# The later batch tiles turned whole, with four transposes each, and split into high and low parts behind the turn

## The edit

From tile 5 on, a tile is no longer split before it is turned. ScalarE writes the sample-major copy `emb_t`, which was made before for the store to memory, padded from 24 to 32 fields; TensorE turns that copy with four transposes of 128x128 into one bank of `misc`, right behind `turn_x2` and ahead of the third contraction of the slot; ScalarE copies the high parts out with eight copies of 24x256 (which round to fp32r), and VectorE makes the low rests with eight subtractions of 24x256 that read `misc`. Three of these stand behind product 7, two behind product 9, three behind product 10; the last one releases `gram_of`. ScalarE's `split_hi` and VectorE's `split_lo` (128x384 each) are gone for these tiles. Tiles 0 to 4 are turned as before, with the low part's rows moved from 24 to 32. `x0p` has three buffers for two, the spreads and pair sums read 56 rows for 48, and GpSimd's gathers wait for `emb_t` alone from tile 7 on.

```diff
--- before.py
+++ after.py
@@ -65,7 +65,9 @@
 GROUPS = SLOTS // GP
 NB = B // 512
 HALF = 256
-TURNED = 2 * F
+LO = 32
+TURNED = LO + F
+WHOLE = 5
 NS = len(SMALL)
 MOST = F - NS - 3
 LAST_BUT = [f for f in range(F) if f not in SMALL][MOST]
@@ -113,8 +115,9 @@
         emb = sb("emb", [TB, 2, F, D])
         parts = sb("parts", [TB, D, 64], F32R)
         rows_of = sb("rows_of", [128, HGS, 128])
-        emb_t = sb("emb_t", [TB, 2, D, F])
-        x0p = sb("x0p", [128, 2, 2, BLK], F32R)
+        emb_t = sb("emb_t", [TB, 2, D, LO])
+        by_block = sb("by_block", [128, 128])
+        x0p = sb("x0p", [128, 3, 2, BLK], F32R)
         squares = sb("squares", [128, 3, COLS])
         x1 = sb("x1", [128, 2, BLK])
         x1w = sb("x1w", [128, 2, HGS, COLS])
...
@@ -173,7 +177,7 @@
         LAST = SLOTS - 1
-        x0_rows = bass.AP(x["x0_rows"].tensor, 0, [[D * F, B], [1, D * F]])
+        x0_rows = bass.AP(x["x0_rows"].tensor, 0, [[D * LO, B], [1, D * LO]])
         def x1_bank(p):
@@ -229,6 +233,15 @@
         def sums_of(q):
             return None if q == 0 or q + 2 >= SLOTS else "late" if q in (2, 4) else "plain"
+
+        def whole_rows(e, k):
+
+            return misc[0][32 * e:32 * e + F].rearrange("p (j k g b) -> p k g j b", j=4, k=2, b=CB)[:, k]
+
+        def x0p_rows(t, e, k, part):
+
+            rows = x0p[64 * k + LO * part:64 * k + LO * part + F, t % 3].rearrange("p s c -> p (s c)")
+            return rows.rearrange("p (g j e b) -> p e g j b", g=2 * GC, e=4, b=CB)[:, e]
         block = ctx.enter_context(nc.Block())
@@ -267,6 +280,8 @@
             def store_emb_t(t):
                 sp.wait_ge(emb_t_done, t + 1)
+                if t == 0:
+                    sp.wait_ge(pads_zeroed, 2)
                 sp.dma_start(x0_rows[t * TB:(t + 1) * TB, :], emb_t[:, t % 2, :, :].rearrange("p d f -> p (d f)"))\
                   .then_inc(emb_t_stored[t % 2], 16)
...
@@ -320,7 +335,7 @@
                 pool.wait_ge(ids_in[min(t, 1)], 16)
                 if t >= 2:
-                    pool.wait_ge(lo_done, t - 1)
+                    pool.wait_ge(lo_done, min(t - 1, WHOLE))
                     pool.wait_ge(emb_t_done, t - 1)
                 for f in range(F):
                     if t < 2 and f in SMALL[:PICKS_OF[t]]:
@@ -359,12 +374,19 @@
                 for r in range(4):
                     for odd in range(2):
                         rows = pair[64 * odd:64 * odd + TURNED].rearrange("p k (j r g b) -> p r g (k j) b", r=4, g=GC, b=CB)
-                        cols = x0p[64 * (r % 2):64 * (r % 2) + TURNED, t % 2, r // 2, :]
+                        cols = x0p[64 * (r % 2):64 * (r % 2) + TURNED, t % 3, r // 2, :]
                         last = nc.scalar.activation(cols.rearrange("p (g j e b) -> p e g j b", g=GC, e=2, b=CB)[:, odd],
                                                     rows[:, r], copy)
                     if r == 1:
                         last.then_inc(half_turned, 1)
                 last.then_inc(turn_copied, 1)
+
+            def copy_whole(t):
+
+                act.wait_ge(whole_turned, t - WHOLE + 1)
+                for e in range(4):
+                    for k in range(2):
+                        nc.scalar.activation(x0p_rows(t, e, k, 0), whole_rows(e, k), copy).then_inc(whole_hi, 1)
             def square(p, c, b):
@@ -421,7 +443,7 @@
                 act.wait_ge(gathered[t % 2], gathers_of(t))
                 if t >= 2:
                     act.wait_ge(emb_t_stored[t % 2], stores_of(t - 2))
-                nc.scalar.activation(emb_t[:, t % 2, :, :], emb[:, t % 2].rearrange("p f d -> p d f"), copy).then_inc(emb_t_done, 1)
+                nc.scalar.activation(emb_t[:, t % 2, :, 0:F], emb[:, t % 2].rearrange("p f d -> p d f"), copy).then_inc(emb_t_done, 1)
             def copy_gram(q, part):
@@ -493,11 +515,12 @@
                 if sums == "plain":
                     square(p, 0, n % 2)
                 copy_x2t(q - 1)
+                if t is not None and t >= WHOLE:
+                    copy_whole(t)
                 if t is not None and t <= 4:
                     split_hi(t)
                     turn_emb(t)
                 if ahead is not None and q >= 10:
-                    split_hi(ahead)
                     turn_emb(ahead)
                 if q >= 9 and q % 8 == 1:
                     hidden1(nb, 0, n % 2)
@@ -505,9 +528,9 @@
                     hidden2(nb, n % 2)
                 if sums == "plain":
                     square(p, 1, (n + 1) % 2)
-                if t is not None:
+                if t is not None and t < WHOLE:
                     copy_turned(t)
-                else:
+                elif t is None:
                     copy_gram(q - 1, 0)
                     copy_gram(q - 1, 1)
                 if q >= 9 and q % 8 == 1:
@@ -666,7 +688,7 @@
             def split_lo(t):
                 dve.wait_ge(hi_done, t + 1)
-                nc.vector.tensor_tensor(parts[:, :, F:2 * F], emb[:, t % 2].rearrange("p f d -> p d f"),
+                nc.vector.tensor_tensor(parts[:, :, LO:LO + F], emb[:, t % 2].rearrange("p f d -> p d f"),
                                         parts[:, :, 0:F].bitcast(F32), ALU.subtract).then_inc(lo_done, 1)
             def product(q, s):
@@ -693,6 +715,14 @@
                 dve.wait_ge(x1_summed, p - 1)
                 nc.vector.tensor_tensor(x1[:, p % 2, :], x1_bank(p)[:, :], third[:, :], ALU.add).then_inc(x1_copied, 1)
+            def rest_of(t, e, k):
+
+                n = 8 * (t - WHOLE) + 2 * e + 2
+                dve.wait_ge(whole_hi, n)
+                last = nc.vector.tensor_tensor(x0p_rows(t, e, k, 1), whole_rows(e, k), x0p_rows(t, e, k, 0).bitcast(F32), ALU.subtract)
+                if e == 3 and k == 1:
+                    last.then_inc(turn_copied, 1)
+
             def sum_x1(p):
                 dve.wait_ge(x1_copied, p + 1)
                 nc.vector.tensor_reduce(sum1[:, p * BB:(p + 1) * BB], x1[:, p % 2, :].rearrange("p (g d b) -> p g b d", d=D, b=CB),
@@ -710,10 +740,11 @@
                 t = tile_turned_in(q)
                 for s in range(STEPS):
                     product(q, s)
+                    if t is not None and t >= WHOLE and s in (7, 9, 10):
+                        for i in {7: (0, 1, 2), 9: (3, 4), 10: (5, 6, 7)}[s]:
+                            rest_of(t, i // 2, i % 2)
                     if s == 3 and q > GP and q % GP == 1:
                         add_odd(q // GP - 1)
-                    if s == 3 and t is not None and t > 4:
-                        split_lo(t)
                     if s == 5 and t is not None and t <= 4:
                         split_lo(t)
                     if s == 10 and q == 0:
@@ -745,7 +776,8 @@
             for k in range(2):
                 nc.vector.memset(tables[:, 3 * k:3 * k + 3, HOTS[3 * k] * D:(HOTS[3 * k] + 1) * D], 0.0).then_inc(tables_padded, 1)
-            nc.vector.memset(parts[:, :, 2 * F:64].bitcast(F32), 0.0).then_inc(pads_zeroed, 1)
+            nc.vector.memset(parts[:, :, :].rearrange("p d (k f) -> p d k f", f=LO)[:, :, :, F:].bitcast(F32), 0.0).then_inc(pads_zeroed, 1)
+            nc.vector.memset(emb_t[:, :, :, F:], 0.0).then_inc(pads_zeroed, 1)
             nc.vector.memset(mix[:, :, :], 0.0).then_inc(pads_zeroed, 1)
             widen_ids(0)
             dve.wait_ge(places_done, 2)
...
@@ -828,6 +860,12 @@
                     last = nc.vector.tensor_copy(cols.rearrange("p (g k j e b) -> p k e g j b", g=GC, k=2, e=2, b=CB)[:, 1, odd], rows)
                 if r % 2 == 1:
                     last.then_inc(turn_helped, 1)
+            dve.wait_ge(ident_in, 16)
+            for k in range(2):
+                for half in range(2):
+                    cols = ident[:, half * 64 + k * BB:half * 64 + k * BB + BB].rearrange("p (c b r) -> p c r b", r=2, b=CB)
+                    nc.vector.tensor_copy(by_block[:, k * 64 + half * BB:k * 64 + half * BB + BB].rearrange("p (c r b) -> p c r b", r=2, b=CB), cols)\
+                        .then_inc(blocks_ordered, 1)
             for q in range(SLOTS):
                 slot(q)
             add_odd(GROUPS - 1)
@@ -850,12 +888,23 @@
                                             parts[:, 2 * j:2 * j + 2, :].rearrange("b e p -> b (e p)").bitcast(F32), order)
                 m.then_inc(turned, 1)
+            def turn_whole(t):
+
+                pe.wait_ge(emb_t_done, t + 1)
+                if t == WHOLE:
+                    pe.wait_ge(pads_zeroed, 2)
+                    pe.wait_ge(blocks_ordered, 4)
+                for j in range(4):
+                    m = nc.tensor.transpose(misc[0][:, j * 128:(j + 1) * 128], emb_t[:, t % 2, 4 * j:4 * j + 4, :].rearrange("b e f -> b (e f)"),
+                                            by_block[:, :])
+                m.then_inc(whole_turned, 1)
+
             def spread_x0(n):
                 q, f = n // FGS, n % FGS
                 for k in range(2):
                     rows = slice(64 * k, 64 * k + TURNED)
```

(35 more changed lines are left out.)

## The program it belongs to

```python
e = jnp.stack([tbl_f[ids[:, f]] for f in range(24)], axis=1)      # (2048, 24, 16)

def _cin_forward(X0, Ws):            # Ws: (24*24, 64), (24*64, 64), (24*64, 64)
    Xk, outs = X0, []
    for W in Ws:
        Wr = W.reshape(24, Xk.shape[1], W.shape[1])
        Xk = jnp.einsum('bfd,bhd,fho->bod', X0, Xk, Wr)
        outs.append(Xk.sum(axis=2))
    return jnp.concatenate(outs, axis=1)

z = _cin_forward(e, (W0, W1, W2)).reshape(2048, -1)
h = jnp.concatenate([z, dense_ctx], axis=1)
h = jnp.maximum(h @ W_top1 + b_top1, 0.0)      # 512
h = jnp.maximum(h @ W_top2 + b_top2, 0.0)      # 256
y = h @ W_top3                                 # (2048, 1)
```

## The kernel as it stood

| | us |
|---|---|
| median of 3 runs | 697.29 (697.26 to 698.9) |
| the profiled execution's own time | 696.91 |
| its span | 695.1 |
| TensorE (PE) busy | 674.3 (97%) |
| VectorE (DVE) busy | 503.3 (72%) |
| ScalarE (ACT) busy | 306.7 (44%) |
| GpSimd (POOL) busy | 392.1 (56%) |
| share of PE in the chain that ended last | 88% |
| share of DVE in it | 7% |
| share of ACT in it | 2% |

### One profiled run, no edit

How to read it: one execution, slowest core, us unless ns; L and a number is a source line. 1 busy time by engine, 2 the same in 40 slices (tenths; PEclk the granted TensorE clock), 3 DMA queues, 4 the chain that set the end, 5 groups by cost and what they waited for, 6 DMA issues and landing times.

```text
span 695.1 us, 12229 instructions
## 1 busy us (share of the span) xinstructions
PE 674.3 (97%) x4790; PEld 275.3 (40%) x4790; DVE 503.3 (72%) x519; ACT 306.7 (44%) x530; POOL 392.1 (56%) x460
## 2 busy tenths in 40 slices
PE   6789999999999999999999999999999999999997
PEld 6523233343334333344334333343334333343355
DVE  7657677868897585768887567577888568486950
ACT  0264455455445442544445452444444443433143
POOL 6774777777777777747776773737777111101000
PEclk9899999999999999999999999999999999999999
DMA  8304486766775766538675774547777663456700
GB/s 139 54 7 94 90 151 136 139 101 114 146 153 105 135 133 122 103 66 147 133 151 116 133 145 93 93 93 136 142 138 140 125 128 74 93 113 124 133 5 1
DMA packets 93971, 77.28 MB, mean 111 GB/s; under 512 B 53027, under 2 KB 62457, under 8 KB 93897
## 3 DMA queue, kind: packets, MB, share of 16 engines
q1 hardware_dynamic: 81165, 72.97, 54.1%
q0 software_dynamic: 11968, 3.09, 3.9%
q10 hardware_dynamic: 780, 0.43, 0.2%
HBM read 9.32 MB, written 3.15 MB: 18 GB/s over the span
## 4 chain that ended last, share of the span: by engine, by line
PE 88%; DVE 7%; DMA 2%; ACT 2%; issue 1%; SPq 0%; DVEq 0%; ACTq 0%
PE acc L909 47%; PE acc L880 8%; PE ring L858 5%; PE misc L928 4%; PE misc L939 3%; PE ring L957 3%; DVE prod L684 3%; PE ring L872 3%; PE misc L917 2%; PE misc L849 2%; PE ring L948 2%; PE acc L900 2%; PE ring L949 1%; DVE x1w L743 1%; PE ring L983 1%; DMA x1w<-x 1%
## 5 line engine op out<-in xcount | busy, mean ns | idle before, releaser
L684 DVE TENSOR_TENSOR prod<-ring,x1w 128x1024 f32<-128x1024 f32 x384 | 443.0, 1216 | 139.9 <-PE ring L858 125.7
L330 POOL DMA_INDIRECT emb<-in_table,idx x374 | 355.5, 951 | 154.5 <-issue 142.9
L909 PE MATMUL acc<-prod,w 128*64 128x512 f32 x1536 | 366.5, 602 | 0.8 <-DVE prod L684 0.6
L909 PEld LDWEIGHTS acc<-prod,w 128*64 128x64 f32 x1536 | 96.9, 136 | 190.5 <-issue 146.5
L376 ACT ACTIVATE squares<-ring 120x1024 f32<-120x1024 f32 (+1 forms) x75 | 76.8, 1025 | 173.7 <-PE ring L872 140.0
L880 PE MATMUL acc<-squares,w 120*64 120x512 f32 x288 | 73.8, 596 | 0.3 <-ACT squares L376 0.2
L432 ACT ACTIVATE gram<-misc 128x400 f32<-128x400 f32 x64 | 51.3, 906 | 37.9 <-PE misc L928 35.3
L312 POOL TENSOR_TENSOR halves<-x 128x256 f32<-128x256 f32 x20 | 15.3, 765 | 91.8 <-ACT x L391 47.1
L363 ACT ACTIVATE x0p<-misc 48x256 fp32r<-48x256 f32 x120 | 45.4, 379 | 10.0 <-PE misc L849 7.7
L858 PEld LDWEIGHTS ring<-x0p,wide 48*128 48x128 f32 x192 | 17.9, 183 | 77.3 <-issue 62.5
L858 PE MATMUL ring<-x0p,wide 48*128 48x512 f32 x192 | 47.8, 494 | 0.1
(11 more groups left out here) (120 smaller groups left out, 428.0 us busy)
## 6 DMA issues: line engine op xcount, KB each, us to landing
x1w<-x SPq DMA_DIRECT2D x244, 256.0 KB, 5.5
emb<-in_table,idx POOLq DMA_INDIRECT x374
x_rows<-emb_t SPq DMA_DIRECT2D x16, 192.0 KB, 2.3
diag<-x_rows SPq DMA_DIRECT2D x128, 24.0 KB
w<-in_w SPq DMA_DIRECT2D x3, 384.0 KB
wt<-in_wt SPq DMA_DIRECT2D x1, 512.0 KB
wt1a<-in_wt SPq DMA_DIRECT2D x1, 256.0 KB
tables<-in_table ACTq DMA_DIRECT2D x3, 78.1 KB
```

What stands on the lines that cost most here:

```text
L330: nc.gpsimd.indirect_dma_start(out=emb[:, t % 2, f, :], out_offset=None, in_=x["tables"][f], in_offset=bass.IndirectOffsetOnAxis(ap=idx[:, ...
L684: nc.vector.tensor_tensor(prod[:, (STEPS * q + s) % NZ, :], ring[n % 2].rearrange("p k c -> p (k c)"), x1w[:, q % 2, h, :], ALU.mult).then ...
L909: m = nc.tensor.matmul(acc[q % 2][H * k:H * k + H, :], w1[:, h * FGS + f, :], z[:, k * BLK:(k + 1) * BLK], start=s == 0, stop=s == STEPS - 1)
```

## Timing with the edit

Slower: a run takes 1.4% more time than it did.

The kernel after takes 707.49 us (median of 4 runs, 706.41 to 709.03), against 697.27 us for the kernel before in the same comparison: ratio 1.0141, 95% interval 1.011 to 1.0172. It is 1.4% slower, 10.2 us for a forecast loss of 3.5, and above the range.

A forecast was written before the change was run, and what follows sets the result against it. It took TensorE, busy 97% of the span, as the bound, with VectorE close behind. Losses of 6.7 us in slots 7, 13, 15, 21, 23 less 3.2 us kept in six others gave 3.5 us slower: 700.8 us, range 694.5 to 703.5.

The forecast's parts named there:

- the price of the five subtractions: Behind products 9 and 10, between a spread and the slot's end: five subtractions at some 0.36 us each, 1.8 us.
- the room that it saw in three slots: Slots 11, 19, 27, among six tile slots where VectorE has 2 to 5 us to spare: each keeps 0.4 to 0.6 us.
- the change saves little on TensorE: Eight transposes go (about 1.1 us), four come beside x2 (about 0.5): 0.6 us saved per tile, 6.6 us for eleven.
- the subtractions cost VectorE more than it can hide in the four ordinary slots: Slots 13, 15, 21, 23: pair sum comes 0.5 + 1.8 - 1.03 later, about 1.2 us lost in each.
- Slot 7: Slot 7: 1.2 us lost, and some 0.7 more for the reduction that VectorE also does there.
- The slots with the first layer of the top network (9, 17, 25): Slots 9, 17, 25: VectorE has 2 to 5 us to spare (4.83 behind slot 17), so each keeps 0.4 to 0.6 us.
- The rival that was named: Subtractions take nearer 0.25 us and fit VectorE's gaps, TensorE keeps its 6.6 us in most slots: 692 us; faster 0.25.
- The gathers: GpSimd's gathers, throughout the kernel: said to be off the chain, with no time put on them.

## Review

### Why the prediction was wrong

The main cause: with the change VectorE, not TensorE, sets the time from the spread of products 8 to 11 to the first pair sum of the next slot, in eight of the eleven slots that turn a tile whole (7, 11, 13, 15, 19, 21, 23, 27), and the change puts five of its eight subtractions there. With these five left out the kernel took 691.59 us, where it took 707.49 with them; the third of the other three then released the Gram products. With five such subtractions added to the kernel before, it took 704.12 us, where it took 698.21 without. The forecast was 700.8 us for 697.3 before. Two steps of it failed, the price of the five subtractions and the room that it saw in three slots.

- That the change saves little on TensorE held. The forecast was 0.6 us a tile. Without the late subtractions ten of the eleven tile slots kept 0.65 to 0.70 us.
- That the subtractions cost VectorE more than it can hide in the four ordinary slots (13, 15, 21, 23, with no layer of the top network) held in kind and was too small in size: 1.2 us each was forecast, 1.76 us measured. The forecast was 0.5 us for the transposes beside x2 and 1.8 us for the five subtractions, less 1.03 us of idle time, which is 1.27 and was called about 1.2. The missed term is the price of the five subtractions. They were put at 0.36 us each, 1.8 us together, as if they overlapped their neighbours as the products do. They started 0.43 to 0.44 us apart, and the products between them lost their overlap too, so that VectorE's work from product 8 to product 15 grew by 2.36 us, from 9.84 (10.87 less 1.03 idle) to 12.2. With 2.36 for 1.8 and the measured 0.45 for 0.5 the same sum gives 1.78. When five subtractions were added to the kernel before, such a slot lost 1.3 us; with the same five kept in the first 32 partitions, where the products' operands start too, it lost 0.5.
- The Trainium skill bears on this in "VectorE: DVE Perf Modes", section "Two Vector instructions with no wait between them": an instruction is held until every earlier Vector instruction has finished if an input or its output starts in another quadrant (group of 32 partitions) than the last one read from, or written to, the same memory (SBUF or PSUM). Here the trace agrees: subtractions of 24x256 with changing start partitions started 0.43 to 0.44 us apart, those in one quadrant 0.33.
- The step that failed outright is the one on the three slots with a second layer of the top network (11, 19, 27). The forecast was that VectorE has 2 to 5 us to spare in these and in slots 9, 17 and 25, and that each keeps 0.4 to 0.6 us. Measured in slots 11, 19 and 27: 0.66 us lost each. The low end of that room is the 2.15 us of idle time that VectorE had in the kernel before in front of product 12. These are its rows in slot 19, VectorE first and then TensorE with the eight transposes (L849) between the spread and the pair sum:

```profile
446.55 4.61 DVE L684 TENSOR_TENSOR prod<-ring,x1w 128x1024 f32<-128x1024 f32 x4 [2.15 <-PE ring L858]
```

```profile
438.58 0.50 PE L858 MATMUL ring<-x0p,wide 48*128 48x512 f32 x2
...
439.25 1.18 PE L849 MATMUL misc<-ident,parts 128*128 128x128 f32 x8
...
451.31 0.49 PE L872 MATMUL ring<-x0p,pair_sums 48*120 48x512 f32 x2
```

The eight transposes held TensorE for 1.10 us of this stretch. Once they are gone, TensorE arrives 1.10 us sooner and only about 1.05 us of that idle time is left to hide 2.36 us. The same 1.10 us was counted twice, as TensorE's gain and as VectorE's room. The timelines after of slot 19, VectorE first and then TensorE, show both: VectorE has 7.41 us idle ahead of product 8 and none behind it, and the pair sum at 459.94 waits 0.84 us.

```profile
438.92 1.28 DVE L722 TENSOR_TENSOR x0p<-misc,x0p 24x256 fp32r<-24x256 f32 x3
447.61 2.35 DVE L706 TENSOR_TENSOR prod<-ring,x1w 128x1024 f32<-128x1024 f32 x2 [7.41 <-PE ring L907]
...
455.19 9.13 DVE L706 TENSOR_TENSOR prod<-ring,x1w 128x1024 f32<-128x1024 f32 x8
```

```profile
446.99 0.50 PE L907 MATMUL ring<-x0p,wide 56*128 56x512 f32 x2
...
459.94 0.50 PE L921 MATMUL ring<-x0p,pair_sums 56*120 56x512 f32 x2 [0.84 <-DVE prod L706]
```

The stretch from the spread at 446.99 to this pair sum is 12.95 us; before it was 12.73 (438.58 to 451.31) with the eight transposes in it. Its gain is lost whole, and the 0.45 us of transposes put beside x2 come on top. When all eight subtractions stood in the 7.41 us ahead of product 8, the three slots together took 4.0 us less and kept 0.67 us each, and the kernel took 700.97 us.
- Slot 7 was put at 1.9 us lost, 1.2 and 0.7 for a reduction that VectorE also does there, and cost 2.79 us with slot 8. The reduction took 1.19 us behind product 7 and leaves no gap for the three subtractions ahead of product 8 either; without the five late ones slots 7 and 8 still lost 0.40 us.
- The slots with the first layer of the top network (9, 17, 25) kept 0.69 us each; 0.4 to 0.6 was forecast.
- The terms account for the miss: slots 9, 11, 17, 19, 25 and 27 kept 0.1 us together for 3.2 forecast (3.1), the four ordinary slots lost 0.56 more each (2.2), and slot 7 lost 0.9 more. With the 3.5 us that were forecast these 6.2 make 9.7 us, and 9.8 were measured in the slots.
- Of the two failed steps the price weighs more, by an estimate from these numbers. The forecast's sum with 2.36 us for 1.8 alone gives about 704.2 us: 0.56 more in each of slots 7, 13, 15, 21 and 23, and 0.2 in each of slots 11, 19 and 27, where 2.36 exceeds 2.15. The sum with the 1.10 us counted once alone gives about 702.7 us: slots 11, 19 and 27 then lose 0.1 each (0.45 and 1.8, less 2.15), where they were to keep 0.5. Only both together come near the measured time.
- The rival that was named, subtractions of nearer 0.25 us that fit VectorE's gaps and 692 us, did not come about: they took 0.42 us. That the kernel took 691.59 us with the five late ones left out is near that number, but by another way.
- What looks like a second cause is none. TensorE waits 5.4 us for the last subtraction ahead of the Gram products. With these moved behind the contraction of product 10 the kernel took 708.15 us; the wait went to the products and the pair sum.
- The gathers, which the forecast called off the chain, have 9% of the chain that ended last in the kernel after. That cost nothing: with the Gram products moved they have no part in it, and the loss from slot 3 on was the same 9.8 us.

### What to carry to other kernels

Where two engines alternate through a small ring, compare their chains over the same stretch after the change, not the idle time before it: the idle time that a trace shows on the second engine shrinks by whatever the first one saves there. Put small work of the second engine in a stretch in which the first has a long job of its own (VectorE was idle for 7.4 us there), since in slots 11, 19 and 27 five subtractions of 0.42 us cost 1.3 us each time behind products 9 and 10 and nothing ahead of product 8.

### What the hardware showed that was not expected

Small VectorE instructions that move from quadrant to quadrant cost more than their own length. Five subtractions of 24x256 that change start partitions made VectorE's work from product 8 to the end of product 11 7.06 us; the same five within the first 24 partitions made it 6.26 us. The whole kernel went from 704.12 to 701.09 us, each with its own runs of the kernel before (698.21 and 696.61); these times alone would not settle it, as the intervals of the two ratios overlap, but from slot 3 on the profiles show 7.26 us lost and 2.75.

The fp32 additions of 64x256 in the kernel before had a median of 423 ns. The Trainium skill, "VectorE: DVE Perf Modes", section "The TRN2 errata", has (N + 151) / 0.96 ns for an fp32 addition, which gives an estimate of 424 ns for 256 elements; the trace agrees. The subtractions, with one input in PSUM, had 420 ns with changing start partitions and 401 ns in one quadrant.

TensorE's clock at the start of the kernel differs between executions. The windows from 40 to 45 us (busy us of PE, PEld, DVE, ACT and POOL with numbers of instructions, then the granted clock) are, before, after, and in the kernel with five subtractions in one quadrant, which has the start of the kernel before:

```profile
40.00:45.00 5.00, 4.47 (x20) 1.48 (x18) 1.76 (x2) 3.11 (x4) 3.78 (x5) 1.00 0.08 7
```

```profile
40.00:45.00 5.00, 4.97 (x14) 1.26 (x12) 0.00 (x0) 0.60 (x1) 3.78 (x5) 0.62 0.07 7
```

```profile
40.00:45.00 5.00, 4.74 (x20) 1.44 (x16) 0.00 (x0) 1.08 (x2) 3.78 (x5) 0.84 0.07 7
```

The granted clock is the mean over the window of the levels 1.2 and 2.4 GHz: 1.00 is 2.4 GHz throughout, 0.62 and 0.84 are windows in part at 1.2. Ahead of them TensorE idled 1.38 us for VectorE's copies of the first tile in both kernels. The first copy of x2 came 3.06 us later than before in the kernel after and 2.32 us later in the kernel with the unchanged start. In the kernel with the Gram products moved, which has the start of the kernel after, the granted clock of this window was 1.00 and the copy came 0.30 us earlier than before. So the time lost here comes and goes with either start and is not the change's. That is why the comparisons of slots begin at slot 3.
